# Gated linear attention, an MLP and an eight-expert layer on one core: another order at the start, a common block for the last columns of W1 and W3, fewer fillers

### Which function is being tuned?

```python
# x: (4, 512, 256), float32; two residual layers
x = x + attn(layernorm(x)); x = x + moe(layernorm(x))

def attn(x):                      # 16 heads, key width 8, value width 16
    xn = rmsnorm(x, ln1_w)
    q, k, v = xn @ Wq, xn @ Wk * scaling, xn @ Wv
    gk = log_sigmoid(xn @ Wkg1 @ Wkg2 + bkg2) / 16
    g = xn @ Wg + bg
    # over the 512 positions: S = S * exp(gk_t) + k_t v_t^T ; o_t = q_t S
    o = silu(g) * normalize_per_head(o)
    x = x + o @ Wo
    xn2 = rmsnorm(x, ln2_w)
    return x + silu(xn2 @ W1) * (xn2 @ W3) @ W2      # hidden width 704

def moe(x):                       # 8 experts, the top 2 of each token
    logits = x @ gate_w + gate_b
    top_val, top_idx = top_k(logits, 2)
    w = softmax(top_val) * alpha[top_idx]
    return sum over experts of w_e * (gelu(x @ fc1_w[e] + fc1_b[e]) @ fc2_w[e] + fc2_b[e])
```

### What does the change do?

The last 64 columns of W3 are loaded into the free half of W1's last block, so that one product of 128 rows gives both the last up part (rows 0 to 63) and the last gate part (rows 64 to 127) of a unit; the sixth gate product and the zeroing of the pads go. ScalarE and VectorE work on 64 rows there. At the start the low-rank gate comes between the two value products, the soft gate between the two value copies, and on VectorE the first scan ahead of the second unit's scales and of the low part of Wg, with the second scan ahead of the second unit's split. Behind the routing tables 6 fillers stand before the first transposes where 17 stood, and 3 after them where 4 stood.

```diff
-            sp.dma_start(raw_3[:, :, 0:MLP], W3.rearrange("(k p) n -> p k n", p=P)).then_inc(ld_w3, 16)
+            w3_rows = W3.rearrange("(k p) n -> p k n", p=P)
+            sp.dma_start(raw_1[:, :, MLP:MB * P], w3_rows[:, :, (MB - 1) * P:MLP]).then_inc(ld_w1, 16)
+            sp.dma_start(raw_3[:], w3_rows[:, :, 0:(MB - 1) * P]).then_inc(ld_w3, 16)
...
-            nc.gpsimd.memset(raw_1[:, :, MLP:MB * P], 0.0).then_inc(pads_set, 1)
-            nc.gpsimd.memset(raw_3[:, :, MLP:MB * P], 0.0).then_inc(pads_set, 1)
...
                 if f >= 2:
                     mlp_down(b, f - 2)
-                if f < MB:
+                if f < MB - 1:
                     mlp_gate(b, f)
...
             values(0, 0)
+            gate_in(0)
             values(0, 1)
-            gate_in(0)
             queries(0)
...
-            pe.wait_ge(ld_table, 16)
+            pe.wait_ge(packed, E)
+            keep_busy(ring[1][:], 6)
+            turn(0, first=True)
             keep_busy(ring[1][:], 3)
-            for e in range(E):
-                pe.wait_ge(packed, e + 1)
-                keep_busy(ring[1][:], 1)
-            pe.wait_ge(row_in_ready, 1)
-            keep_busy(ring[1][:], 2)
-            keep_busy(ring[1][:], 4)
-            turn(0, first=True)
-            keep_busy(ring[1][:], 4)
...
             values(0, 0)
+            gate_soft(0)
             values(0, 1)
             queries(0)
-            gate_soft(0)
             decays(0)
             keys(0)
+            variance(1)
             act.wait_ge(ld_g, 16)
             nc.scalar.copy(wg[0][:], raw_g[:].rearrange("p k (h d) -> p k d h", d=HD)).then_inc(split_raw, 1)
-            variance(1)
...
-                if n % 2 == 0:
+                if n == 1:
+                    key_value(0, 2)
+                    key_value(0, 3)
+                elif n > 0 and n % 2 == 0:
...
-                dve.wait_ge(h3_ps, MB * b + f + 1)
...
-                V.tensor_tensor(prod[f % 3][:, 0:w], up_ps[1][:, 0:w], act1[f % 2][:, 0:w], ALU.mult).then_inc(prod_ready, 1)
+                if f < MB - 1:
+                    dve.wait_ge(h3_ps, (MB - 1) * b + f + 1)
+                    V.tensor_tensor(prod[f % 3][:, 0:w], up_ps[1][:, 0:w], act1[f % 2][:, 0:w], ALU.mult).then_inc(prod_ready, 1)
+                else:
+                    V.tensor_tensor(prod[f % 3][0:MLAST, 0:w], up_ps[0][MLAST:2 * MLAST, 0:w], act1[f % 2][0:MLAST, 0:w],
+                                    ALU.mult).then_inc(prod_ready, 1)
...
-            decay_log(0)
-            attn_stats(1)
-            mean_square(1)
-            dve.wait_ge(split_raw, 4)
-            low_part(wg, raw_g[:].rearrange("p k (h d) -> p k d h", d=HD), w_attn)
-            scales(1)
...
+            attn_stats(1)
...
+            decay_log(0)
...
+            def second_start():
+                mean_square(1)
+                dve.wait_ge(split_raw, 4)
+                low_part(wg, raw_g[:].rearrange("p k (h d) -> p k d h", d=HD), w_attn)
+                scales(1)
...
                 step(0)
+                if p == 0:
+                    second_start()
+                    step(1)
                 if coming < U:
                     attn_split(coming)
-                step(1)
+                if p > 0:
+                    step(1)
```

More of the change, by code:

```diff
@@ L143, in build @@
         w1 = [s1(f"w1{i}", [P, KB, MB * P], F32R) for i in range(2)]
-        w3 = [s1(f"w3{i}", [P, KB, MB * P], F32R) for i in range(2)]
+        w3 = [s1(f"w3{i}", [P, KB, (MB - 1) * P], F32R) for i in range(2)]
         w2 = s1("w2", [P, MB, D])
@@ L193, in build @@
             raw_1 = sb("raw_1", [P, KB, MB * P], F32, early)
-            raw_3 = sb("raw_3", [P, KB, MB * P], F32, early)
+            raw_3 = sb("raw_3", [P, KB, (MB - 1) * P], F32, early)
             fill = sb("fill", [P, E * COLS, 4], I32, early)
@@ L471, in _ @@
             sp.dma_start(gate_sb[:], gate_w.rearrange("(k p) n -> p k n", p=P)).then_inc(ld_route, 16)
-            sp.wait_ge(pads_set, 4)
+            sp.wait_ge(pads_set, 2)
             sp.dma_start(table_view, fill[:]).then_inc(filled, 16)
@@ L529, in _ @@
             nc.gpsimd.memset(fill[:], 0).then_inc(pads_set, 1)
-            pool.wait_ge(pads_set, 3)
+            pool.wait_ge(pads_set, 1)
             nc.gpsimd.memset(fill[:, :, 1:2], NOWHERE).then_inc(pads_set, 1)
@@ L1092, in mlp_high @@
             def mlp_high(b):
-                late(act, h3_ps, MB * b)
+                late(act, h1_ps, MB * b)
                 for kb in range(KB):
@@ L1101, in mlp @@
                 late(act, prod_ready, MB * b + f - 1)
-                nc.scalar.activation(act1[f % 2][:, 0:WIDTH[b]], up_ps[0][:, 0:WIDTH[b]], ACT.Silu).then_inc(act1_ready, 1)
+                K = P if f < MB - 1 else MLAST
+                nc.scalar.activation(act1[f % 2][0:K, 0:WIDTH[b]], up_ps[0][0:K, 0:WIDTH[b]], ACT.Silu).then_inc(act1_ready, 1)
             def route_norm(b):
@@ L1197, in _ @@
                 if p == 0:
-                    for i, (raw, w, ld) in enumerate([(raw_1, w1, ld_w1), (raw_3, w3, ld_w3)]):
-                        act.wait_ge(ld, 16)
-                        act.wait_ge(pads_set, 2)
+                    for raw, w, ld, n in [(raw_1, w1, ld_w1, 2), (raw_3, w3, ld_w3, 1)]:
+                        act.wait_ge(ld, 16 * n)
                         nc.scalar.copy(w[0][:], raw[:]).then_inc(w_mlp_hi, 1)
```

### Where does the old version spend its time?

One profiled execution on the slowest core, in us unless ns is written; L12 is line 12 of the kernel. 1 busy time (PEld: TensorE's weight loads), 2 busy tenths in 40 slices (PEclk: granted clock), 3 DMA queues, 4 the chain that ended last, 5 costly groups with the idle time before them and its releaser, 6 DMA issues.

```text
span 619.7 us, 9697 instructions
## 1 busy us (share of the span) xinstructions
PE 520.2 (84%) x3228; PEld 416.3 (67%) x3241; DVE 375.2 (61%) x670; ACT 290.2 (47%) x530; POOL 276.9 (45%) x250
## 2 busy tenths in 40 slices
PE   1687679899999888888986679999999997899970
PEld 1453225676767456656852279999999997899970
DVE  3377998679897979753443153335543367657451
ACT  5566126633851254137420075445545386668440
POOL 2022653244242655470243432544744556646543
PEclk9979789899999979997996789999999999899995
DMA  7561432131532242015015322322532345554330
GB/s 235 154 184 39 135 102 68 57 115 34 171 103 68 69 136 70 0 36 170 2 35 171 119 94 85 51 51 35 138 88 35 52 118 163 178 164 106 47 51 10
DMA packets 40820, 57.92 MB, mean 93 GB/s; under 512 B 6645, under 2 KB 27146, under 8 KB 40650
## 3 DMA queue, kind: packets, MB, share of 16 engines
q1 hardware_dynamic: 31498, 47.07, 24.0%
q0 software_dynamic: 9280, 10.31, 9.5%
HBM read 46.41 MB, written 12.26 MB: 95 GB/s over the span
## 4 chain that ended last, share of the span: by engine, by line
PE 42%; issue 13%; POOL 6%; DVE 4%; DMA 4%; ACT 2%; POOLq 0%; DVEq 0%; ACTq 0%
PE up_ps L366 4%; PE up_ps L367 4%; PE up_ps L368 4%; POOL routing_table L550 2%; PE ring L366 2%; PE ring L368 2%; PE ring L367 2%; PE mix_ps L368 2%; PE ring L626 2%; PE mix_ps L366 2%; PE res_ps L368 2%; PE mix_ps L367 2%; PE res_ps L367 2%; PE res_ps L366 2%; POOL qs L542 2%
## 5 line engine op out<-in xcount | busy, mean ns | idle before, releaser
L542 POOL TENSOR_TENSOR qs<-state_all,q_sb 128x512 f32<-128x512 f32 x64 | 94.4, 1479 | 158.2 <-DVE state_all L1345 155.3
L589 POOL DMA_INDIRECT out_dram<-y_out,row_out x42 | 76.5, 1821 | 80.9 <-DVE y_out L1662 69.2
L1345 DVE TENSOR_TENSOR_SCAN state_all<-decay,kv 128x512 f32<-128x512 f32 x64 | 83.4, 1312 | 0.1
L1247 ACT CAST hidT<-hid 128x1024 fp32r<-128x1024 f32 x42 | 42.1, 1054 | 65.1 <-PE res_ps L368 59.6
L1324 DVE TENSOR_TENSOR kv<-vrep,k_sb 128x512 f32<-128x512 f32 x64 | 64.3, 1047 | 0.0
L576 POOL DMA_INDIRECT landing<-normed_rows,row_in x46 | 49.0, 1066 | 24.4 <-POOL row_in L573 16.1
L550 POOL DMA_INDIRECT routing_table<-record,where x32 | 37.9, 1184 | 48.3 <-DVE where L1480 40.4
L1647 DVE TENSOR_TENSOR hidT<-hid,hidT 128x1024 fp32r<-128x1024 f32 x42 | 49.6, 1222 | 12.8 <-ACT hidT L1247 12.8
L366 PE MATMUL up_ps<-xT,ew 128*128 128x256 f32 x168 | 48.5, 289 | 9.0 <-DVE xT L1633 7.3
L366 PE MATMUL ring<-ew,hidT 128*128 128x256 f32 x168 | 48.7, 290 | 2.7 <-DVE hidT L1647 2.7
L368 PE MATMUL up_ps<-xT,ew 128*128 128x256 f32 x168 | 48.0, 286 | 0.0
(11 more groups left out here) (234 smaller groups left out, 1387.4 us busy)
## 6 DMA issues: line engine op xcount, KB each, us to landing
vrep<-v_rows SPq DMA_DIRECT2D x64, 256.0 KB, 3.4
raw_e<-in_L_ffn_fc_w_dram SPq DMA_DIRECT2D x16, 1024.0 KB, 5.8
xin<-in_L_attn_x_dram SPq DMA_DIRECT2D x4, 512.0 KB, 5.4
v_rows<-vT SPq DMA_DIRECT2D x8, 256.0 KB, 3.2
out_dram<-x SPq DMA_DIRECT2D x4, 512.0 KB, 3.2
normed_rows<-x SPq DMA_DIRECT2D x4, 512.0 KB, 3.4
raw<-in_L_attn_W_dram SPq DMA_DIRECT2D x2, 704.0 KB, 6.7
b_bc<-in_L_ffn_fc_b_dram SPq DMA_DIRECT2D x1, 1024.0 KB, 6.0
```

The costliest lines, as they stand in the source:

```text
L542: nc.gpsimd.tensor_tensor(qs[d % QS][:, 0:w], state(b, d), q_sb[b % 2][:, 0:w], ALU.mult).then_inc(qs_ready, 1)
L589: nc.gpsimd.indirect_dma_start(out=out_rows, out_offset=bass.IndirectOffsetOnAxis(ap=row_out[:, h:h + 1], axis=0), in_=y_out[:, h, :], in_ ...
L1345: V.tensor_tensor_scan(state(b, d), decay[b % 2][:, 0:w], kv[n % 4][:, 0:w], initial, ALU.mult, ALU.add).then_inc(state_ready, 1)
```

### What were the times without the change?

| what | before |
|---|---|
| median of three runs | 626.44 us |
| the profiled execution | 621.47 us, its span 619.7 us, mean granted clock 0.937 |
| PE, DVE, ACT, POOL busy | 520.2, 375.2, 290.2, 276.9 us |

### What did the forecast say?

TensorE, busy almost without a gap from about 360 us, was taken to bound the end, so starting the experts sooner ends the kernel sooner. 2.2 + 1.4 + 2.1 = 5.7 us, 5 kept: 621.4 us, range 615.5 to 626.2.

### Did it help?

The kernel now needs 0.58% less time.

The kernel with the change took 622.59 us (median of 12 runs, 619.78 to 626.46), the kernel before 627.38 us (median of 12, 624.05 to 629.72). The ratio is 0.9942, with a 95% interval of 0.9914 to 0.9970: 3.6 us faster, between 1.9 and 5.4.

The account below looks back on a forecast made before the run.

Parts of the forecast that it names:

- The fillers: Behind the routing tables: 6 fillers for 17 start the transposes, the split and first expert matmul about 2.2 us sooner.
- The last unit's dropped gate product: Last unit's MLP: only it, routing and tables lead to the experts, so 1.4 us is saved in full.
- The three units before the last: VectorE's recurrence and GpSimd's products share the path, so half of 1.4 us counts: 0.7 us each, 2.1 us in all.
- The front: New order at the start: first two scans come forward, but little is expected; 0, give or take 1 us.
- The feared fall of the clock at the experts' start: Fewer fillers lower TensorE's clock; first tile's 48 fc1 matmuls cost some 5 us more; 629 us possible; slower: chance 0.07.

### Why the direction was right and the sum was not

The main cause of the gain is the fillers, the matmuls that only keep TensorE busy behind the routing tables. In the kernel before, the transposes of the first gathered tile stood in TensorE's queue behind 17 fillers issued after the last wait on the scatter, and the tile's data had been copied 3.4 us before. With 6 in their place, 3 behind the transposes for 4, and the rest of the kernel as it was, it took 624.18 us for 627.14 us, ratio 0.9946 (0.9907 to 0.9985); the whole change has 0.9942 (0.9914 to 0.9970). The common block alone (one product for the last columns of W1 and W3) has 1.0020 and the front alone (the new order at the start) 1.0018, both with 1 in their interval.

- **The fillers, forecast at 2.2 us: right for the stretch that they stand in.** From the first copy of the table to the first expert matmul the traces with 17 fillers took 10.95, 11.59, 10.64 and 11.31 us, those with 6 took 8.85, 8.13 and 8.58 us: 2.6 us less on average (11.12 to 8.52). The 3.4 us by which the kernel with this part alone was faster (0.9 to 5.8) agree with it. That a delay here reaches the end in full, as the forecast took it, is not shown: 22 more fillers put off the first expert matmul by 4.83 us and the kernel by 0.5 us, between 1.9 us saved and 2.9 us lost.
- **The last unit's dropped gate product, forecast at 1.4 us: right.** From its first multiplication to its residual sum the last unit took 23.47 to 23.49 us with the common block and 24.91 to 25.30 us without. No scans run there, and TensorE's product sets the pace: the sixth multiplication comes 2.92 us after the fifth, for 4.52 us.
- **The three units before the last, forecast at half of 1.4 us each, 2.1 us saved: wrong, and this is the step that failed.** It took the dropped matmuls as partly on the path in each unit and did not ask what TensorE does with the time. In the first two units the sixth multiplication waits for VectorE's own scans: 5.72 and 5.73 us after the fifth with the product and 5.83 us without. So TensorE idled 1.85 to 1.86 us in the second unit where it had idled 0.31 us. Its granted clock then lay at 0.50 to 0.67 for most of 8 us in all three traces with the block (1.00 in the four that keep the product), and the fillers and query sums behind ran mostly at that clock. VectorE's gating needs the query sums and stands ahead of the residual sum (it had waited 2.62 us in the trace after), so from the last multiplication to the residual sum it took 8.94 to 9.56 us in the place of 6.93. With six fillers in the place of the dropped product the clock was 1.00 and the time 6.97 us. In the third unit the product was on the path in full, and 1.44 us were saved there in all three traces. From the first unit's residual sum to the third's, the traces with the block took 121.87, 121.83 and 119.97 us, those without 119.57, 120.58, 119.73 and 119.58 us: 1.4 us lost on average where 2.1 us were forecast as saved. That eats the last unit's gain, and so the common block as a whole gave nothing that the runs can show.
- **The front, forecast at 0, give or take 1 us: right, as far as the runs can tell.** The kernel with this alone had a ratio of 1.0018 (0.9981 to 1.0055). The first scan came 4.76 us sooner, but the second unit's split hangs on the low part of Wg, which went behind that scan. The fourth scan lay between 49.0 and 49.4 us with the new order and between 48.5 and 50.0 us without.
- **The feared fall of the clock at the experts' start** did not come: the first tile's fc1 ran at a granted clock of 1.00 in all eight traces, with 6, 17 or 39 fillers. The second tile's ran at 0.77 before and 0.80 after. From the first fc1 matmul to the second tile's first GELU it was 13.47 us before and 13.28 us after.

The sum of 5.7 us, of which 5 were kept, thus held 2.1 us too much for the middle units and nothing for what they lost; 3.6 us were measured. With the three units as the traces show them the terms are 2.6 + 1.4 - 1.4 = 2.6 us, inside the interval of 1.9 to 5.4. The 5 us that were kept lie inside it too, but that is in part luck, as the interval is wide and one term of the sum had the wrong sign.

The Trainium skill, page "TensorE: Matmul & The Clock Gate", section "HAM oscillation — how this bites in real kernels", describes a kernel whose waits for DMA, of some 3 to 5 us, between short groups of matmuls dropped TensorE to its lower clock, so that each next group started there. These traces agree in the effect, behind a shorter wait: after 1.85 to 1.86 us of waiting the down product took 3.46 and 3.53 us for its eight matmuls in two traces and 2.73 us in a third, where it ran at the lower level only in part, and 1.99 us where the clock had held.

### What carries over to other kernels?

Count the fillers that stand in an in-order queue ahead of the work they are to keep fast: any that run after that work's data have come put it off. How much of that the end of the kernel shows has to be measured: taking eleven away gained 3.4 us here (0.9 to 5.8), and adding 22 cost nothing that the runs can show. Before matmuls are dropped, read what releases the engine's next instruction; if another engine does, the time saved turns into idle time, and the work behind it may run at the lower clock, as in the second unit; if the dropped product does, as in the third, the time is saved. And where executions of one kernel spread by more than the gain, compare traces by stretches of which some are the same in all of them.

### What was not expected of the hardware?

An idle time of 1.85 to 1.86 us in TensorE's queue, for 0.31 us, was followed by the low clock in three traces of three, and by 2.0 to 2.6 us lost on the path: more than the 1.4 us of matmuls that had been dropped. In the first unit, with 1.00 us of idle time at the same place in the trace after, the granted clock stayed at 1.00 and the residual sum came as soon as before (8.29 for 8.25 us).

The router of the last unit, which no kernel here changed, took 9.6 us or 11.2 to 11.7 us, mostly by the clock: its 16 matmuls of 8 columns took 1.95 us in the two faster traces and 3.58 or 3.59 us in the six others.
